# Rebuilding the start of a two-layer transformer kernel: tile-wise projections, four slots, separate rows, two modulation chunks moved by one iteration

**Trace summary.** The page is one execution under the profiler, slowest core; times in us unless marked ns, Lnnn a source line. Parts: engine busy times, 40 slices in busy tenths (PEclk is TensorE's granted clock), DMA queues, the critical chain, the costliest instruction groups (busy, mean ns, idle before and its releaser), DMA issues.

```text
span 2536.1 us, 43160 instructions
## 1 busy us (share of the span) xinstructions
PE 2406.8 (95%) x13984; PEld 1629.8 (64%) x13984; DVE 1754.9 (69%) x4221; ACT 1212.6 (48%) x3463; POOL 843.4 (33%) x1251
## 2 busy tenths in 40 slices
PE   5889999999999999987899999999999999999996
PEld 3556666666666666654666666566666666788885
DVE  5677888887787778879377877868787877312222
ACT  2355444544444544445356657675666656211111
POOL 2333344444444434432144444443333434000000
PEclk9899999999999999998999999999999998999998
DMA  9234221222232212222222122322212242701101
GB/s 346 95 109 110 101 75 68 93 76 101 84 109 84 101 63 73 80 92 79 100 97 101 51 81 93 117 68 80 101 41 91 70 172 81 278 34 71 38 17 38
DMA packets 101613, 238.34 MB, mean 94 GB/s; under 512 B 19688, under 2 KB 23784, under 8 KB 96784
## 3 DMA queue, kind: packets, MB, share of 16 engines
q1 hardware_dynamic: 101392, 235.60, 26.2%
HBM read 155.28 MB, written 80.30 MB: 93 GB/s over the span
## 4 chain that ended last, share of the span: by engine, by line
PE 71%; DVE 17%; issue 5%; DMA 3%; ACT 2%; POOL 1%; SPq 0%; DVEq 0%; ACTq 0%; POOLq 0%
PE bank L1655 32%; PE bank L233 13%; PE bank L249 8%; PE bank L272 8%; PE bank L665 5%; DVE lay_lut_w L648 4%; PE bank L237 3%; DVE lay_nmax L287 3%; DVE lay_pt L319 2%; DMA h_work<-lay_hh 2%; DVE lay_eq L631 1%; ACT lay_w L334 1%; PE bank L477 1%; PE bank L1704 1%; DVE lay_x L385 1%
## 5 line engine op out<-in xcount | busy, mean ns | idle before, releaser
L347 POOL TENSOR_SCALAR lay_w<-lay_w,lay_rs 128x128 f32<-128x128 f32 (+3 forms) x1024 | 680.9, 674 | 1235.5 <-DVE lay_rs L300 1235.2
L334 ACT ACTIVATE lay_w<-bank,lay_nmax 128x128 f32<-128x128 f32 (+3 forms) x1024 | 542.7, 530 | 802.2 <-DVE lay_nmax L287 782.4
L287 DVE TENSOR_REDUCE lay_nmax<-bank 128x1 f32<-128x128 f32 (+3 forms) x1024 | 493.2, 483 | 296.4 <-PE bank L237 292.5
L249 PE MATMUL bank<-all_ident,lay_w 128*128 128x128 f32 x2560 | 458.9, 279 | 24.1 <-DVE lay_pt L319 11.3
L648 DVE SCALAR_TENSOR_TENSOR lay_lut_w<-lay_eq,lay_lut,lay_lut_w 128x528 f32<-128x528 bf16 x480 | 406.7, 847 | 1.7
L249 PEld LDWEIGHTS bank<-all_ident,lay_w 128*128 128x128 f32 x2560 | 305.3, 143 | 76.5 <-issue 35.0
L317 ACT ACTIVATE lay_pt<-bank 128x128 f32<-128x128 f32 (+3 forms) x768 | 320.9, 418 | 64.9 <-PE bank L249 64.7
L233 PE MATMUL bank<-lay_kt,lay_qt 64*128 64x128 f32 (+3 forms) x1024 | 261.1, 491 | 22.9 <-ACT lay_w L334 21.8
L233 PE MATMUL bank<-lay_m_kt,lay_m_qt 32*128 32x256 f32 (+3 forms) x1024 | 252.0, 483 | 11.1 <-ACT lay_w L334 10.2
L1655 PE MATMUL bank<-lay_f_h,lay_f_w 128*128 128x512 f32 (+1 forms) x1056 | 256.0, 395 | 0.0
L1655 PEld LDWEIGHTS bank<-lay_f_h,lay_f_w 128*128 128x128 f32 (+1 forms) x1056 | 196.0, 187 | 43.6 <-issue 0.6
(11 more groups left out here) (157 smaller groups left out, 2998.0 us busy)
## 6 DMA issues: line engine op xcount, KB each, us to landing
h_work<-lay_hh SPq DMA_DIRECT2D x60, 512.0 KB, 3.0
lay_h<-h_work SPq DMA_DIRECT2D x15, 2048.0 KB, 8.0
x_work<-lay_x SPq DMA_DIRECT2D x24, 1024.0 KB, 4.7
lay_x<-x_work SPq DMA_DIRECT2D x24, 1024.0 KB, 5.9
w_work<-lay_lut_w SPq DMA_DIRECT2D x32, 528.0 KB, 3.1
lay_f_w<-w_work SPq DMA_DIRECT2D x11, 1536.0 KB, 11.8
lay_m_h<-h_work SPq DMA_DIRECT2D x8, 2048.0 KB, 8.0
lay_lut_w<-in_idx_dram SPq DMA_DIRECT2D x32, 264.0 KB, 2.8
```

The lines of the kernel that those rows point to most:

```text
L249: mm = pe.transpose(self.bank[self.TURNED[u % len(self.TURNED)]][:, to * P:(to + 1) * P], self.w[:, u % self.WR, m * P:(m + 1) * P], self. ...
L287: dve.tensor_reduce(self.nmax[:, u % self.SMALL:u % self.SMALL + 1], self.scores(u)[:, 0:n * P], AX, ALU.max, negate=True).then_inc(self.s ...
L334: act.activation(self.w[:, u % self.WR, 0:n * P], self.scores(u)[:, 0:n * P], ACT.Exp, bias=self.nmax[:, k:k + 1], accum_out=self.sums[:, ...
L347: pool.tensor_scalar(w, w, self.rs[:, k:k + 1], 1.0, ALU.mult, ALU.mult).then_inc(self.s_norm, 1)
```

**Starting point.**

| what | value |
|---|---|
| median of 3 runs | 2536.68 us (2536.16 to 2537.17) |
| profiled execution | 2538.1 us, span 2536.1 us |
| mean granted TensorE clock | 0.978 |
| TensorE matmul busy | 2406.8 us (95% of the span) |
| VectorE busy | 1754.9 us (69%) |
| ScalarE busy | 1212.6 us (48%) |
| first score matmul starts (timeline of TensorE) | 78.02 us |
| DMA in the stretch 40 to 60 us | share 0.84, 322 GB/s |

**Reference program.**

```python
mod = (_silu(L0_c) @ L0_wmod).reshape(4, 6, 1, -1)
sa, ca, ga, sb, cb, gb = (mod[:, n] for n in range(6))
ga = (2 * (ga >= 0) - 1) * jnp.maximum(jnp.abs(ga), 0.25)
gb = (2 * (gb >= 0) - 1) * jnp.maximum(jnp.abs(gb), 0.25)
h = _layernorm(x) * (1 + ca) + sa
x = x + ga * L0_attn(h)        # 32 query heads, 8 key/value heads of 64, causal, RoPE
h = _layernorm(x) * (1 + cb) + sb
x = x + gb * L0_ffn(h)         # a second causal attention, 16 heads of 32
# layer 1, with mod from L1_c @ L1_wmod: attention with 16 heads of 32,
# then a gated MLP (inner width 1376) whose weights are looked up in a table of 16
```

**Modification.**

- `wmod`'s first 1024 columns are loaded as two transfers with a semaphore each, and the first products wait for one at a time.
- The first projection q waits for the split tiles of `h` one by one (`first.s_lo` at `k + 1`), and not for all four.
- Batch 1's four norm tiles have a slot each (`s_hh1`, in the room of the second half of `qt` and of `kt`) in place of two slots used twice; ScalarE waits for their stores before it writes into that room.
- `s_rows`, `s_gate` and `s_mag` are doubled: group 0 has its own, groups 1 and 2 share the other. Group 2 still waits for the stores of group 1.
- `mod_rows` of group 0 moves from step 15 to step 17 of iteration -1. Group 2 (two chunks) moves from iteration -1 (pieces from step 24, rows at step 29) to iteration 0 (pieces from step 18, rows at step 23), into bank 6; its four piece loads (512 KB each) are issued later, and the first scores wait for two groups in place of three.

```diff
--- before.py
+++ after.py
@@ -578,7 +578,7 @@
 
     def slot(self, q, k):
 
-        return k if q == 0 else k % 2 if q == 1 else 0
+        return k if q < 2 else 0
 
     def stores(self, n, q, k):
 
@@ -756,12 +756,13 @@
     s_x1 = at("s_x1", 142336, [P, TT, D])
     s_x3 = at("s_x3", 103424, [P, TT, D])
     s_part = at("s_part", 158720, [P, 2, D])
-    s_rows = at("s_rows", 158720, [P, D])
-    s_gate = at("s_gate", 160768, [P, D])
-    s_mag = at("s_mag", 162816, [P, D])
+    s_sil1 = at("s_sil1", 101376, [P, KT, 32])
+    s_rows, s_gate, s_mag = ([at(f"{n}{z}", (84992, 111616)[z] + 2048 * j, [P, D]) for z in range(2)]
+                             for j, n in enumerate(("s_rows", "s_gate", "s_mag")))
     s_piece = [at(f"s_piece{n}", o, [P, w]) for n, (o, w) in enumerate(
         [(84992 + 8192 * k, 2048) for k in range(KT)] + [(117760, 2048), (125952, 2048), (150528, 2048), (177664, 2048)] +
-        [(185856, 1024), (189952, 1024), (84992, 1024), (89088, 1024)])]
+        [(117760 + 4096 * k, 1024) for k in range(KT)])]
+    s_hh1 = at("s_hh1", 68608, [P, KT, 2, S], F32R)
     sel = c.sb("sel", [P, B])
 
     fl = Flow(c, bank, [(ITS, HC, HD, True, (1, 2, 3), 2), (B, MH, MD, True, (1, 3, 4), 3), (B, MH, MD, False, (1, 3, 4), 3)],
@@ -770,7 +771,7 @@
     lk = Lookup(c, *lookup, 0, idb, eq, lut_w)
     norm = NormFlow(c, None, ident, res.x, None, None, *next_norm, hh=hh, rows=B + NB)
     norm.single = B - 1
-    first = FirstNorm(c, None, ident, None, None, res.tmp, None, 0, h_gqa, hh=hh, rows=B, share=norm)
+    first = FirstNorm(c, None, ident, None, None, res.tmp, None, 0, h_gqa, hh=hh, slots=KT, rows=B, share=norm)
 
     def third_pair(eng):
 
@@ -794,12 +795,14 @@
     s_g, s_u, s_raw, s_sg, s_act, s_fhi, s_flo, s_dn = (
         c.sem(n) for n in ("g", "u", "gu_raw", "silu", "act", "hhi", "hlo", "down"))
     s_zero, s_const, s_h0 = c.sem("zeroed"), c.sem("constants"), c.sem("h0_stored")
-    s_c, s_e, s_chain, s_sil_out, s_wma, s_x = (
-        c.sem(n) for n in ("c", "c_exp", "mod_chain", "sil", "wm_a", "x_in0"))
+    s_c, s_e, s_chain, s_sil_out, s_x = (
+        c.sem(n) for n in ("c", "c_exp", "mod_chain", "sil", "x_in0"))
+    s_wma = [c.sem(f"wm_a{z}") for z in range(2)]
     s_x1_in, s_x2_in, s_x3_in = (c.sem(n) for n in ("x_in1", "x_in2", "x_in3"))
     s_pc = [c.sem(f"piece{n}") for n in range(3 * KT)]
     s_mm, s_mpart, s_pev, s_c0 = c.sem("mod_mm"), c.sem("mod_part"), c.sem("part_out"), c.sem("cols0")
-    s_used, s_mcopy, s_mod, s_mout = c.sem("piece_used"), c.sem("mod_copied"), c.sem("mod_rows"), c.sem("mod_out")
+    s_used, s_mcopy, s_mod = c.sem("piece_used"), c.sem("mod_copied"), c.sem("mod_rows")
+    s_mout = [c.sem(f"mod_out{g}") for g in range(3)]
     s_mh, s_pj, s_ev, s_vs = c.sem("m_h"), c.sem("pj"), c.sem("pj_out"), c.sem("vsum")
 
     pieces = [(raw_q[:, k, :], wq[:, :, k, :]) for k in range(KT)]
@@ -919,14 +922,15 @@
         return divmod(t - HEADS, MSTEPS) if t >= HEADS else (None, None)
 
     FIRST_T_AT, FIRST_STATS_AT = 6, STEPS - TT
-    PIECE_AT, ROWS_AT = (10, 18, 24), (15, 23, 29)
+    PIECE_AT, ROWS_AT = (10, 18, STEPS + 18), (17, 23, STEPS + 23)
+    MOD_BANK = (0, 1, 6)
     MOD_GROUPS = (((0, 2), (0, 3), (0, 4), (0, 5)), ((1, 0), (1, 1), (1, 2), (1, 3)), ((1, 4), (1, 5)))
     xs = (res.x, s_x1, res.x, s_x3)
 
     def first_of(q):
 
         first.x = first.xn = xs[q]
-        first.hh = h[:, :, :, :].rearrange("p z k s -> p k z s") if q == 0 else hh
+        first.hh = h[:, :, :, :].rearrange("p z k s -> p k z s") if q == 0 else s_hh1 if q == 1 else hh
         first.banks = bank[2:6] if q < 2 else [bank[6], bank[7]] * 2
         return q
 
@@ -981,14 +985,16 @@
             def store_rows(g):
                 hold(sp, s_mod, g + 1, fl.s_tick)
                 for j, (l, n) in enumerate(MOD_GROUPS[g]):
-                    src = (s_gate if n % 3 == 2 else s_rows)[32 * j:32 * j + B, :]
-                    sp.dma_start(layers[l][2][:, n * D:(n + 1) * D], src).then_inc(s_mout, 16)
+                    src = (s_gate if n % 3 == 2 else s_rows)[min(g, 1)][32 * j:32 * j + B, :]
+                    sp.dma_start(layers[l][2][:, n * D:(n + 1) * D], src).then_inc(s_mout[g], 16)
 
             for l, (cT, _, _) in enumerate(layers):
                 sp.dma_start(s_ct[:, l, :, :], cT.rearrange("(k p) b -> p k b", p=P),
                              allow_slow_non_contiguous=True).then_inc(s_c, 16)
             load_x(0, s_x)
-            sp.dma_start(s_wm[:, :, :], layers[0][1][:, 0:2 * D].rearrange("(k p) n -> p k n", p=P)).then_inc(s_wma, 16)
+            for z in range(2):
+                sp.dma_start(s_wm[:, :, z * D:(z + 1) * D],
+                             layers[0][1][:, z * D:(z + 1) * D].rearrange("(k p) n -> p k n", p=P)).then_inc(s_wma[z], 16)
             load_raw_qkv(0)
             load_x(1, s_x1_in)
             for n in range(KT):
@@ -999,22 +1005,20 @@
             for n in range(KT, 2 * KT - 1):
                 load_piece(n)
             hold(sp, s_mpart, 2, fl.s_tick)
-            for n in range(2 * KT - 1, 2 * KT + 2):
-                load_piece(n)
+            load_piece(2 * KT - 1)
             hold(sp, first.s_t, KT, fl.s_tick)
             load_x(2, s_x2_in)
             hold(sp, first.s_lo, KT, fl.s_tick)
             sp.dma_start(h_gqa(0), h[:, :, :, :].bitcast(F32)).then_inc(s_h0, 16)
             first.sp_store(sp, first_of(1), 1)
-            hold(sp, s_used, 1, fl.s_tick)
-            for n in range(2 * KT + 2, 3 * KT):
-                load_piece(n)
             first.stored(sp, 1)
             sp.wait_ge(s_h0, 16)
             hold(sp, s_kv, TT, fl.s_tick)
             sp.dma_start(h[:, :, :, :].bitcast(F32), h_gqa(1)).then_inc(s_h, 16)
             store_rows(0)
-            hold(sp, s_used, KT, fl.s_tick)
+            hold(sp, s_used, KT + 2, fl.s_tick)
+            for n in range(2 * KT, 3 * KT):
+                load_piece(n)
             load_x(3, s_x3_in)
             load_raw_o(0)
             for it in range(-1, ITS + 1):
@@ -1042,7 +1046,8 @@
                 if it == 1:
 
                     hold(sp, first.s_t, KT * (B - 1), fl.s_tick)
-                    sp.wait_ge(s_mout, 16 * 10)
+                    for g, m in enumerate(MOD_GROUPS):
+                        sp.wait_ge(s_mout[g], 16 * len(m))
                 if it == 2:
 
                     hold(sp, first.s_h, KT * B, fl.s_tick)
@@ -1054,10 +1059,11 @@
                     res.sp_load(sp, it - 1, (x_in if it - 1 < B else x_dram)[(it - 1) % B], gate_row(it - 1))
                 if it == -1:
                     store_rows(1)
-                    store_rows(2)
-                    hold(sp, s_used, 3 * KT, fl.s_tick)
+                    hold(sp, s_used, 2 * KT, fl.s_tick)
                 if it in (0, 1):
                     first.sp_store(sp, first_of(it + 2), it + 2)
+                if it == 0:
+                    store_rows(2)
                 if 0 <= it and it + 2 < ITS:
 
                     if it < 2:
@@ -1216,6 +1222,9 @@
                 if i is None:
                     return
                 act.wait_ge(s_tr, NT * i + n + 1)
+                if n >= NQT and i == 0 or n == 0 and i == 1:
+
+                    first.stored(act, 1)
                 src = bank[6 if ("t", n) in SIDE[6] else 7]
                 if n >= NQT:
                     act.activation(kt[:, i % 2, n - NQT, :], src[:, :], ACT.Copy).then_inc(s_qt, 1)
@@ -1321,6 +1330,9 @@
                     fl.take_turned(act, u)
                 g = fl.group_at(step)
                 if g is not None:
+                    if g == 0:
+
+                        act.wait_ge(s_mout[0], 16 * 4)
                     if g == ITS * KT:
 
                         act.wait_ge(res.s_y, TT * ITS)
@@ -1425,22 +1437,25 @@
 
             def mod_rows(g):
                 dve.wait_ge(s_used, KT * (g + 1))
-                if g >= 1:
-
-                    dve.wait_ge(s_mout, 16 * sum(len(m) for m in MOD_GROUPS[0:g]))
-                ins = dve.tensor_copy(s_rows[:, :], bank[(0, 1, 0)[g]][:, :])
+                rows, gate, mag = (t[min(g, 1)] for t in (s_rows, s_gate, s_mag))
+                if g == 2:
+
+                    dve.wait_ge(s_mout[1], 16 * 4)
+                if g == 1:
+                    dve.tensor_copy(s_sil1[:, :, :], s_sil[:, 1, :, :]).then_inc(s_sil_out, 1)
+                ins = dve.tensor_copy(rows[:, :], bank[MOD_BANK[g]][:, :])
                 ins.then_inc(s_mcopy, 1)
                 dve.wait_ge(s_mcopy, g + 1)
-                link(dve.scalar_tensor_tensor(out=s_mag[:, :], in0=s_rows[:, :], scalar=-1.0, in1=s_rows[:, :],
+                link(dve.scalar_tensor_tensor(out=mag[:, :], in0=rows[:, :], scalar=-1.0, in1=rows[:, :],
                                               op0=ALU.mult, op1=ALU.max))
-                link(dve.tensor_scalar(s_mag[:, :], s_mag[:, :], 0.25, None, ALU.max))
-                link(dve.tensor_scalar(s_gate[:, :], s_rows[:, :], 0.0, 2.0, ALU.is_ge, ALU.mult))
```

(36 more changed lines are left out.)

**After the run.** About level: a run takes 0.18% less time than it did.

The kernel after takes 2531.98 us, the median of 22 runs (2528.91 to 2534.76). The kernel before, run beside it, took 2536.38 us (22 runs, 2531.03 to 2541.59). The ratio is 0.9982, with a 95% interval of 0.9976 to 0.9988: 4.4 us faster, or 0.18%. Run again later, it gave 0.9984 (0.9975 to 0.9993).

The account below looks back on a forecast made before the run. TensorE was taken to bound the whole span, but to idle behind transfers and VectorE's in-order program in the first 78 us. First scores about 11 us earlier, 4 us back: 2536.7 - 11 + 4 = 2529.7, said as 2529.5 us, range 2523 to 2535.

Parts of the forecast that it names:

- The wait of 4.7 us ahead of the transposes of q: Before the first scores: TensorE lost 4.68 us while VectorE did group 0's rows ahead of the last RoPE; counted 4.7 us.
- Group 2's pieces and small waits: Ahead of the first scores: moving group 2 frees TensorE of 3.8 us of pieces and about 1.5 us of waits.
- The split load of weights: At the first products (3.58 us): half start earlier if the load's first half lands earlier; counted 1 us of 1.8.
- The tile-wise start of the projections: At the first projections: gives nothing, as VectorE has batch 1's norm to do before taking their result.
- what comes back: In iteration 0: group 2's pieces mostly fit TensorE's idle time, its rows on VectorE mostly show; counted 4 us back.
- The prediction's rival: Iteration 0: batch 1's read into `h` arrives late, group 2's rows hinder VectorE, all 11 us lost; 2539 us, slower 0.07.

**Why the prediction was right in its range, and where it was off.**

The prediction was 2529.5 us, from 2523 to 2535, with 0.66 for faster by over 0.2% and 0.27 for within 0.2%. The kernel took 2531.98 us against 2536.38 us: faster by 4.4 us, 0.18%, where 7.2 us were forecast. The way and the range were right; the size was off, and the outcome fell, by a little, into the class that had 0.27.

**The main cause of the gain** is the order of work ahead of the first exponential. Two things stood one behind the other there in the kernel before: TensorE's wait of 4.7 us for the last RoPE, which VectorE did only after the modulation rows of group 0 (four chunks), and group 2 (two chunks), whose sums TensorE had to finish and whose rows VectorE did ahead of the first maximum. With the new order of group 0's rows alone, the first exponential came at 82.0 us in place of 83.2 us and the kernel took 2535.9 us, a ratio of 0.9997, because TensorE's wait for the copy of group 2's sums grew from 0.8 to 4.8 us. With the move of group 2 alone it came at 75.9 us and the kernel took 2537.0 us, 1.0001, with 4.0 us of the wait for the RoPE left. With just the two together it came at 70.6 us and the kernel took 2532.8 us, 0.9989 with an interval of 0.9980 to 0.9998. That is 12.6 us earlier, where the two alone give 1.2 and 7.3 us: 4.1 us of it exist only when both waits are gone.

**How far that is shown.** For the first exponential the traces show it. For the end, the pair's interval lies just below 1, but those of the three ratios (each 0.0018 wide) overlap, so the times don't show that the parts need each other. The profiles speak against it at a later mark: at the lookup of iteration 1 (where ScalarE starts to convert the looked-up weights, at 226.4 us in the kernel before), behind which all kernels have the same instructions, the leads over the kernel before are 4.1 us for the order alone, 0.8 us for the move alone and 5.5 us for both, nearly their sum. These are single profiles against a mean of two, and two profiles of one kernel differ by about 1 us there. Whether the split load, the slots and the tile-wise start make up the difference between 0.9989 and 0.9982 isn't shown either.

**What iteration 0 took back.** This is the lead of the kernel after over the kernel before, in us, in two profiles of each:

| at | first pair | second pair |
|---|---|---|
| first scores | 8.7 | 8.6 |
| first exponential | 12.5 | 12.3 |
| first transpose of q in iteration 0 | 12.7 | 9.1 |
| second transpose of q | 13.6 | 10.4 |
| first transpose of k in iteration 0 | 9.9 | 6.4 |
| lookup of iteration 1 | 8.4 | 6.2 |
| end of the program | 4.4 | 5.6 |

The moved pieces stand between the first transposes of q, and the lead grew there; the moved rows stand ahead of the first transpose of k, and 3.6 and 3.5 us of lead went there. From the first transpose of q to the first of k it took 20.7 to 21.3 us in the four profiles with group 2 in iteration -1 (mean 21.0 us), and 22.9 to 23.9 us in the five with it in iteration 0 (mean 23.5 us), the kernels with added transposes left out. So the moved work costs 2.5 us there, and not the 4 us that the prediction had.

From the first exponential to iteration 0's lookup the same nine profiles differ by more, 67.9 us and 73.8 us as means. But 3.4 of these 5.9 us lie ahead of the first moved piece, so they are no price of the moved work. They are close to what the mark itself gives: the first exponential comes 5.1 to 5.3 us after the first scores where VectorE still has group 2's rows to do, and 1.4 us after them where it hasn't, and TensorE works on in between.

**Step by step.** The prediction's gain had four terms.
- The wait of 4.7 us ahead of the transposes of q, put down to VectorE's order and not to the slots: right. It is 0.9 us after the change, and the first transpose came 4.9 us earlier. With two slots for batch 1's norm tiles put back in place of four, the kernel took 2531.9 us, so nothing can be measured of the slots, though a store of 9.3 us stood in the chain of waits.
- Group 2's pieces and small waits, 5.3 us ahead of the first scores: too much. That stretch got 3.8 us shorter. The pieces had covered TensorE's waits for ScalarE, which evicts each transpose from the one bank, and two of those waits came out (0.7 us each) once the pieces had gone. And a part of the 3.8 us isn't the pieces': in the kernel before, the first matmuls behind the wait of 4.7 us ran at a granted clock of 0.58 (64.8 to 68.0 us) and took 3.24 us, where the same number took 1.92 us in the kernel after.
- The split load of weights, 1 us: too much. The first products ended at 15.1 us and not at 16.5 us, but VectorE began the first tile of `h` at 22.54 us and not at 22.75 us, 0.2 us earlier. The 16 transposes in between took 3.06 us and not 1.90 us. The profile doesn't show why, as it grants the full clock to both; they took 0.7 us longer in a second profile of the kernel before, too.
- The tile-wise start of the projections, 0: right. They started at 23.25 us and not at 27.04 us, and then waited 6.5 us for VectorE, where they had waited 3.7 us.

So the first scores came 8.7 us earlier, and not 11 us. The prediction took 4 us off for what comes back; from the first scores to the lookup of iteration 1 the lead fell from 8.7 to 7.3 us, means of the two pairs, by 1.4 us. The two errors nearly cancel, 7.3 us against 11 - 4 = 7, and that is luck. The prediction's rival, that the read of batch 1 comes late and iteration 0 pays all back, did not come: in the first profile of the kernel after TensorE waited for no transfer between 13.2 and 240 us.

**The step that failed** is the last one, unspoken: that what is ahead after iteration 0 is ahead at the end. At the lookup of iteration 1 the lead was 7.3 us, close to the 7.2 us forecast; at the end of the same profiles it was 5.0 us (2535.7 and 2530.7 us), and 4.4 us by the medians of 22 runs. The first pair lost 4.0 us on that way and the second 0.6 us.

**What stays open** is where those 2 to 3 us go. They can be seen in one profile, but not laid to the change. Twice in the first profile of the kernel after TensorE ran at 1.2 GHz, its lower clock, for a part of a stretch in which the kernel before had the full 2.4 GHz for the same instructions. These are windows of the kernel after and then of the kernel before (length, busy times by engine, granted clock third from the end):

```profile
171.00:175.00 4.00, 3.61 (x16) 2.38 (x17) 2.20 (x7) 1.97 (x4) 0.24 (x1) 0.57 0.00 0
1202.00:1206.50 4.50, 4.50 (x15) 3.56 (x15) 2.77 (x5) 1.86 (x6) 1.59 (x2) 0.63 0.00 0
```

```profile
181.00:184.00 3.00, 2.69 (x18) 1.89 (x19) 2.08 (x5) 1.87 (x4) 0.17 (x1) 1.00 0.00 0
1209.00:1212.30 3.30, 3.30 (x19) 2.69 (x18) 2.80 (x5) 1.54 (x5) 1.60 (x2) 1.00 0.00 0
```

The lead fell by 1.4 us at the first, which came right after a wait of 2.5 us, and by 1.6 us at the second, where 12 matmuls of the output projection took 4.49 us and not 3.00 us. Only the second lies behind the lookup of iteration 1. The Trainium skill, page "TensorE: Matmul & The Clock Gate", section "What's actually happening", has a gate in front of the array that lets only a part of the clock's pulses through when TensorE has been less busy. The rows agree only in part: the first drop stands behind an idle stretch, but the kernel before had the same wait of 2.53 us at that place and kept the full clock.

The same length also varies without any change: the rest behind the lookup of iteration 1 took 2313.6 and 2310.7 us in two profiles of the kernel after, 2309.7 and 2310.0 us in two of the kernel before, and 2309.7 to 2313.6 us over eleven profiles of nine kernels. A delay put in on purpose isn't swallowed when it is long: with the first scores 7.9 us later, the end came 8.9 us later, by about 2.7 us either way; with 2.6 us it came 2.3 us later, which that interval can't tell from nothing. Whether the change makes those drops likelier isn't settled.

**What to carry to other kernels.**

Ahead of a point that everything waits for, list every wait in front of it, not the longest alone. Two that stand one behind the other hide each other: with the wait for the last RoPE gone, the one for group 2's copy grew from 0.8 to 4.8 us. Each change alone can then measure as nothing (0.9997 and 1.0001 here, with 0.9989 for the pair, in intervals that overlap), so look at the waits and not only at the time.

Work taken off an engine is worth less than its own length if it had been filling that engine's waits. Moving it under a stretch where another engine feeds the path costs most of its length there: 4.0 us of VectorE's rows took 3.5 us of the lead. Measure that price between two marks close around the moved work. From a mark far ahead of it, one that the change itself shifts, it looked like 5.9 us here; between close marks it was 2.5 us.

A transfer in the chain of waits of an engine that is ahead may be no gain to be had: a store of 9.3 us went out of it here, and nothing of that could be measured.

**What the runs showed of the hardware.**

- The same instructions took 2309.7 to 2313.6 us from one execution to another, and the times of one kernel spread over 2.7 to 10.6 us. With 11 executions the interval of a ratio is 0.0018 wide, as wide as the gain of 0.18% is large; with 22 it is 0.0012.
- The granted clock fell to half for short stretches at places that differ between executions of one kernel: 12 projection matmuls right behind the first scores took 3.01 us in one profile of the kernel after and 4.10 us in the other, with a granted clock of 1.00 and 0.67. Over eleven profiles they took 2.98 to 3.01 us in five and 4.04 to 4.92 us in six. The two profiles with added transposes on TensorE right ahead of the scores are among the five.
- Two pieces of the moved work took 3.62 us at a granted clock of 0.50 and the next two 1.91 us.
- 36 added transposes on TensorE took 4.09 us and 72 took 9.64 us; in the second the granted clock was 0.50 from 68 to 70 us, just behind the first of them.
